# Cross-attention and a routed FFN on one core: scores and head products in parts of TensorE's array, another order of all engines

### What is the reference?

```python
x = x + xattn(layernorm(x), ctx, ctx)      # 16 heads of 8 features, 64 keys, biases on Q, K, V and the output
h = layernorm(x)
top1 = argmax(mean(h, axis=1) @ Wr + br)   # one expert of 8 for each batch element
out = x + relu(h @ W1[top1] + b1[top1]) @ W2[top1] + b2[top1]   # 128 -> 512 -> 128
```

### What does the change do?

The change rewrites the program. All 25 steps (-3 to 21) are unrolled. In step t stand the scores for the maxima of t, the scores and exponentials of t - 1, the head products of t - 2, the output projection and second layernorm of t - 3, the routing of t - 4, the FFN of t - 5 and the last addition of t - 6. The first five steps have an order of their own on every engine (`RAMP`, `LATE`, `VLATE`), K and V are projected and placed piece by piece inside the first nine steps, and all inputs' first layernorms are kept in full arrays.

The heads lie differently. For the maxima the rounded part of K is placed once for all batch elements by ScalarE and VectorE (`k_all`, four masked copies), and the product takes 32 rows of the array: eight products in four row tiles and four PSUM banks. For the exponentials `k_diag` now has 64 rows for two heads and is made by POOL for four batch elements at once: eight products in two row tiles. V and a column of ones lie side by side (`v_all`), so one pass of eight products in four column tiles gives numerators and sums, in alternate rows. ScalarE copies both out (`copy_heads`), two DMAs take them apart (`split_heads`), VectorE inverts, and POOL multiplies; POOL also does the second normalisation (`xn2`). POOL and VectorE write zeros into `k_stack` and `q_stack` first. TensorE multiplies zeros eight times in its early waits (`keep_busy`: four, then two in step -2, two in step 3).

```diff
-        k_diag = sb("k_diag", [P, 2, GROUPS * GK], F32R)
-        v_diag = sb("v_diag", [P, 2, PAIRS, 32])
+        k_all = sb("k_all", [P, SLOTS, B * KEYS], F32R)
+        k_diag = sb("k_diag", [P, SLOTS, B, 2, KEYS], F32R)
+        v_all = sb("v_all", [P, B, PAIRS, 2 * HD, 2])
+        heads_sb = sb("heads_sb", [P, 2, TOK])
+        numer = sb("numer", [P, 2, TOK])
+        denom = sb("denom", [P, 2, TOK])
...
+            def split_heads(n):
+                sp.wait_ge(heads_out, n + 1)
+                if n >= 2:
+                    sp.wait_ge(inv_done, n - 1)
+                sp.dma_start(denom[:, n % 2], heads_sb[1::2]).then_inc(denom_in, 16)
+                if n >= 2:
+                    sp.wait_ge(attn_done, n - 1)
+                sp.dma_start(numer[:, n % 2], heads_sb[0::2]).then_inc(numer_in, 16)
...
-            def diag_k(i, j, age):
...
+            nc.gpsimd.memset(zeros[:], 0.0).then_inc(zeros_set, 1)
+            nc.gpsimd.memset(k_stack[:, :, 4 * KEYS:], 0.0).then_inc(kzero_pool, 1)
...
+            def diag_k(c, h):
+                some = slice(PIECE * c, PIECE * (c + 1))
+                pool.wait_ge(kstack_in[min(c, 2)], 16 * 3)
+                nc.gpsimd.tensor_scalar(k_diag[:, :, some, h, :],
+                                        k_stack[:, :, cols_of(c)].rearrange("p s (b k) -> p s b k", k=KEYS),
+                                        const_col("half_mask", h), const_col("max_rows", h), ALU.mult, ALU.add
+                                        ).then_inc(kdiag_done, 1)
...
+            def copy_heads(n):
+                act.wait_ge(pv_done, n + 1)
+                if n >= 1:
+                    act.wait_ge(numer_in, 16 * n)
+                    act.wait_ge(denom_in, 16 * n)
+                nc.scalar.copy(heads_sb[:], bank_g[:]).then_inc(heads_out, 1)
...
-            def scores_for_max(i, j, q, age):
-                n, par = 2 * i + j, j % 2
-                for half in range(2):
-                    use = 2 * q + half
-                    if age >= 1 or use >= 2:
-                        pe.wait_ge(max_done, 4 * n + use - 1)
-                    if age >= 1 and use == 1:
-                        pe.wait_ge(maxt_done, n)
-                    for g in (2 * half, 2 * half + 1):
-                        mm = nc.tensor.matmul(ps_max[half][:, (g % 2) * GK:(g % 2 + 1) * GK],
-                                              q_stack[0:SR, par, g, q * P:(q + 1) * P],
-                                              k_diag[0:SR, par, g * GK:(g + 1) * GK], start=True, stop=True)
-                    mm.then_inc(smax_done, 1)
-
...
+            def keep_busy(bank, times):
+                for _ in range(times):
+                    nc.tensor.matmul(bank[:, 1, :], zeros[:, 0:P], zeros[:], start=True, stop=True)
+
+            pe.wait_ge(zeros_set, 1)
+            keep_busy(bank_f, 4)
             pe.wait_ge(cst_in[0], 16)
...
+            def scores_for_max(n):
+                par = n % 2
+                pe.wait_ge(qhi_done, n + 1)
+                pe.wait_ge(kall_dve, 1)
+                pe.wait_ge(kall_act, 4 * (n // PIECE) + 1)
+                if n >= 1:
+                    pe.wait_ge(max_done, 4 * n)
+                if 1 <= n <= RAMP:
+                    pe.wait_ge(maxt_done, n)
+                if n >= 2:
+                    pe.wait_ge(exp_done, GROUPS * (n - 1))
+                if n >= 6:
+                    pe.wait_ge(hid_done, 4 * (n - 5))
+                for q in range(QT):
+                    for tile in range(4):
+                        rows = slice(32 * tile, 32 * (tile + 1))
+                        mm = nc.tensor.matmul(MAX_BANK[tile][:, q, :], q_parts[rows, par, 0, q * P:(q + 1) * P],
+                                              k_all[rows, :, n * KEYS:(n + 1) * KEYS], start=True, stop=True,
+                                              tile_position=(32 * tile, 0))
...
+            def heads_product(n):
+                if live(n - 4):
+                    pe.wait_ge(y_done, n - 3)
+                elif live(n - 2):
+                    pe.wait_ge(x1_done, n - 1)
+                if n >= 1:
+                    pe.wait_ge(heads_out, n)
+                if n == 0:
+                    pe.wait_ge(v_act, 4)
+                if n == VLATE - 1:
+                    pe.wait_ge(v_act, 8)
+                pe.wait_ge(exp_done, GROUPS * (n + 1))
+                for c in range(PAIRS):
+                    tile, a = c % 4, c // 4
+                    mm = nc.tensor.matmul(bank_g[32 * tile:32 * (tile + 1), a, :],
+                                          v_all[:, n, c].rearrange("p r k -> p (r k)"), probs_t[:, c, :],
+                                          start=True, stop=True, tile_position=(0, 32 * tile))
+                mm.then_inc(pv_done, 1)
+
...
+                for shalf in range(2):
+                    if shalf == 0 and n >= 3:
+                        pe.wait_ge(xn2t_done, n - 2)
+                    if shalf == 1 and live(n + 1):
+                        pe.wait_ge(max_done, 4 * (n + 1) + 2)
+                    for low in range(2):
+                        for i in range(2):
+                            rows = slice(HALF * i, HALF * (i + 1))
+                            slot = 2 * shalf + low
+                            mm = nc.tensor.matmul(SCORE_BANK[2 * shalf + i][:, low, :],
+                                                  k_diag[rows, slot, n].rearrange("p h k -> p (h k)"),
+                                                  q_stack[rows, buf, slot, :], start=True, stop=True)
+                            if low == 1:
+                                mm.then_inc(s_done, 1)
...
```

More of the change, by code:

```diff
@@ L59, in xattn_moe_kernel @@
     B, TOK, D = x.shape
[L60 removed]
+    KEYS = ctx_t.shape[2]
     QT = TOK // P
@@ L305, in _, with stack_k @@
-            pipeline(sp, step, {-2: lambda: stack_k(0, FIRST_B, 1, kstack_in[0]),
-                                0: lambda: stack_k(FIRST_B, B, len(KPIECES), kstack_in[1])})
+            def stack_k(g):
+                cols = k_cols(g)
+                if g == 0:
+                    sp.wait_ge(kzero_dve, 1)
+                else:
+                    sp.wait_ge(kzero_pool, 1)
+                sp.wait_ge(khi_done, g + 1)
+                for row in range(2):
+                    sp.dma_start(k_stack[row::4, :, cols], k_parts[:, 0, cols].bitcast(F32)
+                                 ).then_inc(kstack_in[g], 16)
+                sp.wait_ge(klo_done, g + 1)
+                sp.dma_start(k_stack[2::4, :, cols], k_parts[:, 1, cols].bitcast(F32)).then_inc(kstack_in[g], 16)
@@ new lines, in v_of @@
+            def v_of(c):
+                act.wait_ge(v_proj, max(c + 1, 4) if c >= 2 else c + 1)
+                act.wait_ge(vfill_done, c + 1)
+                for h in range(2):
+                    rows = slice(HALF * h, HALF * (h + 1))
+                    mine = v_all[rows, PIECE * c:PIECE * (c + 1)].rearrange("p b c r k -> p (b c) r k")
+                    nc.scalar.copy(mine[:, :, HD * h:HD * (h + 1), 0],
+                                   v_bank(c)[rows].rearrange("p (c d) -> p c d", d=HD)).then_inc(v_act, 1)
@@ new lines, in logits @@
+            def logits(n):
+                par = n % 2
+                pe.wait_ge(xn2t_done, n + 1)
+                if late(n) and n + 4 < RAMP:
+                    pe.wait_ge(qlo_done, n + 6)
+                elif live(n + 4):
+                    pe.wait_ge(qlo_done, n + 5)
+                if n >= 1:
+                    pe.wait_ge(route_done, n)
+                nc.tensor.matmul(bank_q[0:1, 0, 0:NE], tok_sum[:, par:par + 1], const("wr"),
+                                 start=True, stop=True).then_inc(logit_done, 1)
@@ new lines, in project_o @@
+            def project_o(n):
+                pe.wait_ge(attn_done, n + 1)
+                if live(n + 1):
+                    pe.wait_ge(heads_out, n + 2)
+                elif live(n - 3):
+                    pe.wait_ge(y_done, n - 2)
+                for q in range(QT):
+                    mm = nc.tensor.matmul(bank_g[:, 0, q * P:(q + 1) * P], attn_t[:, q * P:(q + 1) * P],
+                                          const("wo_t"), start=True, stop=True)
+                mm.then_inc(o_proj, 1)
@@ L684, in _, with transpose2 @@
-            pipeline(pe, step, {-2: lambda: project_k([0]), 0: banks_emptied})
+            def transpose2(n):
+                par = n % 2
+                pe.wait_ge(xn2_done, QT * (n + 1))
+                if live(n + 3) and n + 3 >= RAMP:
+                    pe.wait_ge(maxt_done, n + 4)
+                elif live(n + 2):
+                    pe.wait_ge(exp_done, GROUPS * (n + 2) + 2)
+                else:
+                    pe.wait_ge(xn2t_done, n)
+                for q in range(QT):
+                    mm = nc.tensor.transpose(bank_f[:, 0, q * P:(q + 1) * P], xn2[:, par, q, :], ident)
+                mm.then_inc(tr2_done, 1)
```

1218 lines of the change are left out of this document (655 added, 563 removed).

### Where does the old version spend its time?

How to read it: one execution, slowest core, us unless ns; L and a number is a source line. 1 busy time by engine, 2 the same in 40 slices (tenths; PEclk the granted TensorE clock), 3 DMA queues, 4 the chain that set the end, 5 groups by cost and what they waited for, 6 DMA issues and landing times.

```text
span 186.4 us, 4892 instructions
## 1 busy us (share of the span) xinstructions
PE 163.8 (88%) x1414; PEld 128.7 (69%) x1414; DVE 130.8 (70%) x380; ACT 103.7 (56%) x261; POOL 102.8 (55%) x215
## 2 busy tenths in 40 slices
PE   0427787789999999989999999999999999999893
PEld 0215673545786969686969696969696969687583
DVE  1165877789696888878696969696968686857300
ACT  3333355456666658573939393939393927264240
POOL 0405845384856674677584958585858555232220
PEclk9999999999999999999999999999999999999999
DMA  6994188143445453635171727171717272431540
GB/s 177 328 329 120 43 170 203 39 100 111 116 114 143 113 146 70 189 101 147 33 220 32 218 43 215 41 209 32 225 31 230 54 201 65 111 108 54 155 155 28
DMA packets 20751, 24.33 MB, mean 131 GB/s; under 512 B 2304, under 2 KB 16128, under 8 KB 20736
## 3 DMA queue, kind: packets, MB, share of 16 engines
q1 hardware_dynamic: 18896, 22.85, 45.5%
q10 hardware_dynamic: 1840, 1.30, 2.4%
HBM read 13.13 MB, written 2.10 MB: 82 GB/s over the span
## 4 chain that ended last, share of the span: by engine, by line
PE 69%; issue 8%; POOL 5%; ACT 5%; DMA 4%; DVE 4%; SPq 2%; POOLq 0%; ACTq 0%; DVEq 0%
PE ps_pv L564 15%; PE ps_ring L553 13%; PE ps_max L524 8%; PE ps_ring L542 8%; PE ps_q L578 7%; PE ps_pv L578 6%; POOL k_diag L332 4%; DMA x_sb<-in_x 3%; PE ps_o L678 3%; PE ps_o L632 3%; PE ps_q L598 3%; SPq L279 2%; PE ps_max L638 2%; ACT probs_t L412 2%; DVE negmax L732 1%
## 5 line engine op out<-in xcount | busy, mean ns | idle before, releaser
L732 DVE TENSOR_REDUCE negmax<-ps_max 128x8 f32<-128x512 f32 x64 | 41.7, 675 | 4.8 <-PE ps_max L524 4.5
L332 POOL TENSOR_TENSOR k_diag<-k_stack,cst 96x256 fp32r<-96x256 f32 x64 | 37.6, 617 | 7.9 <-DMA k_stack<-k_parts 6.2
L412 ACT ACTIVATE probs_t<-ps_ring 128x512 f32<-128x512 f32 x64 | 34.6, 595 | 9.7 <-PE ps_ring L542 9.7
L564 PE MATMUL ps_pv<-ew,hid_t 128*128 128x128 f32 x256 | 33.7, 276 | 0.5 <-ACT hid_t L419 0.5
L553 PE MATMUL ps_ring<-xn_t,ew 128*128 128x256 f32 x128 | 33.8, 392 | 0.1
L564 PEld LDWEIGHTS ps_pv<-ew,hid_t 128*128 128x128 f32 x256 | 31.2, 191 | 1.5 <-issue 1.2
L419 ACT ACTIVATE hid_t<-ps_ring,ew 128x256 f32<-128x256 f32 x64 | 25.5, 480 | 9.7 <-PE ps_ring L553 9.7
L319 POOL TENSOR_TENSOR ve<-mv,eps_sb 128x2 f32<-128x2 f32 x32 | 6.3, 196 | 42.2 <-DVE mv L746 36.1
L783 DVE RECIPROCAL inv_sum<-ps_q 128x256 f32<-128x256 f32 x16 | 28.0, 1750 | 1.8 <-PE ps_q L578 1.8
L542 PE MATMUL ps_ring<-q_stack,k_diag 112*128 112x256 f32 x128 | 26.9, 317 | 0.1
L524 PE MATMUL ps_max<-k_diag,q_stack 96*128 96x256 f32 x128 | 23.2, 302 | 3.8 <-POOL k_diag L332 2.1
(11 more groups left out here) (62 smaller groups left out, 218.8 us busy)
## 6 DMA issues: line engine op xcount, KB each, us to landing
q_stack<-q_parts SPq DMA_DIRECT2D x64, 96.0 KB, 2.3
ew<-in_experts SPq DMA_DIRECT2D x16, 320.0 KB, 3.1
ew<-in_experts SPq DMA_DIRECT2D x16, 258.0 KB, 2.7
out_y<-y_sb SPq DMA_DIRECT2D x16, 128.0 KB, 1.8
x_sb<-in_x SPq DMA_DIRECT2D x2, 768.0 KB, 10.8
k_stack<-k_parts SPq DMA_DIRECT2D x4, 288.0 KB, 4.6
q_stack<-negmax_t SPq DMA_DIRECT2D x16, 64.0 KB, 2.4
ctx_sb<-in_ctx_t ACTq DMA_DIRECT2D x1, 768.0 KB, 11.4
```

Of the source, the lines that this page charges most:

```text
L332: nc.gpsimd.tensor_tensor(k_diag[0:SR, par, g * GK:(g + 1) * GK].rearrange("r (h k) -> r h k", h=HG), k_stack[:, g, bass.ds(n * KEYS, KEYS ...
L412: nc.scalar.activation(probs_t[:, 2 * g:2 * g + 2, :], ps_ring[(2 + g) % 3][:], ACT.Exp, scale=SCALE).then_inc(exp_done, 1)
L564: mm = nc.tensor.matmul(ps_pv[:, 0, q * P:(q + 1) * P], hid_t[:, c, q * P:(q + 1) * P], w2_of(par, c), start=(c == 0 and q == 0), stop=(c ...
L732: nc.vector.tensor_reduce(negmax[:, par, q, half * 8:(half + 1) * 8], ps_max[half][:].rearrange("p (h k) -> p h k", k=KEYS), AX_X, ALU.max ...
```

### What were the times without the change?

| what | value |
|---|---|
| time, median of 3 runs (range) | 189.26 us (189.08 to 189.73) |
| profiled execution: span from first to last instruction | 186.4 us |
| busy: PE, DVE, ACT, POOL | 163.8, 130.8, 103.7, 102.8 us |
| granted TensorE clock, mean | 1.000 |
| DMA | 24.33 MB |

### Did it help?

Change in run time: -7.4%.

The changed kernel took 175.29 us at the median of six runs (174.07 to 176.33), before it was 189.17 (188.29 to 190.21, six runs): a ratio of 0.926, 95% interval 0.922 to 0.931. Forecast were 176.0. The profiled execution spans 174.5 us and took 176.33, the longest of the six: 1.8 us lie around the span, here and in every run with a span on record, and not the 2.9 that were taken before (those set the span of one execution against the median of others).

What follows compares the result with a forecast made beforehand. In the loop, TensorE's products bound the kernel, then a TensorE-ScalarE circle of 8.28 us a step. Start -8.0, first five steps -2.5, loop -11.4, end +8.6 sum to -13.3: span 173.1, time 176.0 us, range 168 to 187.

Steps and rivals of the forecast that it cites:

- The first five steps: Element 0's first maxima to element 5's: 39.6 us, before 42.1, so -2.5; zero products priced at nothing.
- the loop: Ten steps from element 5's to element 15's maxima: 8.28 us each, 82.8, before 94.2, so -11.4.
- the start: Kernel start to element 0's first maxima: 10.5 us, before 18.5, so -8.0, with 4.6 for POOL's zero fills.
- the end: Element 15's maxima to the last addition: six steps of mean 6.2, 37.2 us, before 28.6, so +8.6.
- The second rival: POOL's fills and copies at 2.1 ns a column instead of 1.4 throughout: 181.3 us; chance 14%.
- plain step: Three of the early steps, turning through maxima, head product, copies, projection, query and exponentials: 6.5 us each.
- its 9.0: Early step from element 1 to 2, with K's last piece on ScalarE in it: 9.0 us.
- its 11.1: Early step from element 4 to 5, with half of V, four copies and two normalisations: 11.1 us.
- the fourth rival: TensorE falls to half rate behind its waits: 12.0 us a loop step, 213.5 in all; chance 4%.
- the circle: Loop: TensorE's down, transposes, maxima, head product, then ScalarE's copy to relus, two hand-overs; one turn per step, 8.28 us.
- the third rival: Loop: everything runs abreast, 7.84 us a step, 6.6 us less: 169.4 us; chance 10%.
- the first rival: Loop: row tiles bring nothing, maxima stay at 0.96, +0.36 in about 15 steps: 181.4 us; chance 14%.

Runs made afterwards that it cites:

- the projection twice: Changed kernel with the output projection issued twice for elements 3 to 12; 178.61 us, ratio 0.948 to the kernel before the change.
- the full rows: Changed kernel with maximum products of elements 12 to 15 on all 128 array rows, K copied with zeros elsewhere; 185.96 us, ratio 0.982 to the kernel before.
- the second try: Changed kernel with more zero products in TensorE's waits of steps 0 to 4, filling holes an earlier attempt left; 170.08 us, ratio 0.899 to the kernel before.
- the kernel with the copy more: Changed kernel with ScalarE copying 256 more columns, to an unread tile, ahead of the query's copy in steps 6 to 15; 177.19 us, ratio 0.935.
- the kernel without zeros: Changed kernel with all eight zero products on TensorE removed; 179.17 us, four runs too scattered for a ratio.

### Why was the prediction right, point by point?

The total was met better than the pieces. The first five steps and the loop have the wrong mechanism; the start and the end are right by luck more than by their terms. The pieces add up to a span of 174.5 us, 1.4 over the forecast's 173.1; the time is 0.7 under its 176.0, because 1.8 us lie around a span instead of 2.9 and because the profiled execution is the longest of six.

**The start** came out at 10.7 us against 10.5, by two errors that cancel. The fill of 3072 columns took 2.66 us, not 4.6 with the 256, and was over at 3.74, before the first statistics were done. But two of the zero products, priced at nothing, stood on the path:

```profile
1.08 2.66 POOL L365 MEMSET k_stack<- 128x3072 f32 x1
...
4.84 0.72 POOL L380 TENSOR_TENSOR rstd<-ve,minus_half 128x2 f32<-128x2 f32 x1
```
```profile
5.61 1.19 PE L634 MATMUL bank_g<-ctx_sb,cst 128*128 128x256 f32 x2 [0.74 <-DMA ctx_sb<-in_ctx_t]
6.60 1.91 PE L622 MATMUL bank_f<-zeros 128*128 128x256 f32 x4
8.30 0.63 PE L792 MATMUL bank_e<-cst,xn 128*128 128x128 f32 x2
```

The first normalisation ended at 6.20; the transposes start at 8.30, right behind the zeros. That these took 1.91 us is a matter of the execution: with the projection twice and with the full rows, the same products take 1.03 us and element 0 stands at 8.7 and 8.9 us, so the 10.7 is luck. It doesn't carry further: element 1 stands at 16.3 to 17.0 us in all of them. The second rival, slow POOL, falls: its fill costs 0.87 ns a column. The Trainium skill (GPSIMD Engine Reference, 4.1 Engine selection) has one-operand work there at roughly line rate, and the trace agrees for fills. It doesn't for the second normalisation: 128 columns in 0.80 us, twice VectorE's 0.37. It is no rate by column either, for a diagonal's 1024 columns take 1.20 us (12.66 on POOL's timeline, two in 2.38). POOL therefore went up to 6.9 us a step where the prediction had it below 6.4; it did not become the bound.

**The first five steps** failed: 43.0 us for 39.6. The prediction's plain step of 6.5 us, its 9.0 and its 11.1 were near for the full rate: the second try has steps of 8.5, 6.2, 6.5 and 10.5 between elements 1 and 5. What failed is the sentence that zero products fill waits and cost nothing, and with it the argument against the fourth rival. The lower rate came, not in the loop's steady steps, where TensorE's rows hold no idle time, but here and in the loop's first step, behind waits: 23 us at 0.50. Filling the waits gave 3.4 to 5.5 us.

**The loop** came out at 80.9 us for 82.8, by a step that takes 9.6 us once and 7.84 mostly. The size was near, the step of the argument was wrong: the circle. In the chain that ended last the loop is products alone, from 55 to 112 us, and does not turn through ScalarE. Taken from the same timelines, the circle is shorter: the copy and each exponential hold up the next instruction for 0.47 to 0.49 us, where 0.60 and 0.52 were taken, the query for 0.36 instead of 0.47, the maxima for 0.25 instead of 0.34 where no wait follows (83.79 to 84.04 in the kernel with the copy more), and the maximum products take 0.44 instead of 0.60. The circle is 7.73, by the run with the copy more. TensorE's own sum was put too low at 7.4, and that figure does not follow from the prediction's own terms: 9.32 less the second head pass, 1.00, and 0.36 for the row tiles leaves 7.96, and the pairs could take 0.48 off at most. As measured, the tiles give 0.96 - 0.44 = 0.52, which leaves 7.80, and 7.84 was measured. The exponentials' pairs brought nothing here: L731 takes 88.36 to 89.25, 0.89, near the upper end of 0.48 to 0.96. But the wait for VectorE is in it; in step 4, without that wait, the eight take 0.67 (47.42 to 48.09). So an estimate from these two is that up to 0.22 us of the 7.84 hang on VectorE; no run tests it. The 7.84 is also what the third rival gave, all abreast, by another way. Row tiles do bring their gain, so the first rival falls. The Trainium skill (TensorEngine Tiling (Array Packing), Tiling Modes, Key Properties) names a drain at a change of tiling; the trace agrees, with 0.14 us more ahead of the row tiles than ahead of full rows, the size taken for it.

**The end** was right in size: 37.3 us for 37.2. The two stages more do have their price. But three of its steps hold a chain of 4 us through VectorE's statistics and POOL's normalisation (145.35 to 149.39 in the first), which the prediction didn't list; its mean of 6.2 a step held by luck more than by working.

### What carries over to other kernels?

Add up the busiest engine's whole stream for a step beside every circle through it, and take the larger: here they lay 0.1 us apart, and only an addition of known size on either showed which one decides. Where TensorE has to wait in a pipeline's first steps, its rate behind the wait is a term of the sum; work of no use in the wait can save time (6 us here), as long as it ends before what is waited for. A mark in the first steps varies between executions (element 0 at 8.7 to 11.1 us here): read it from several before calling it met. Moving work to a faster engine gains nothing where it then stands in front of what ran beside it.

### What did the runs show of the hardware?

Products in different row tiles overtake each other in TensorE's queue: written tile by tile, bank_b's first starts at 78.15 us and bank_a's second, which stands ahead of it, at 78.36. The clock column can read 1.00 while products take twice their time, as in the kernel without zeros (head passes of 1.93 us) and at the start of the changed kernel: there K's projection takes 1.19 us, with the output projection twice 0.67, and the column reads 1.00 in both. After the wait of 5.87 us in the full-row kernel the clock was at 0.50 and a head pass took 1.94 us again; from 122 us on, TensorE having been busy since the wait, it was back at 1.00.
